# Bias of the aggregate on VectorE, half of each sum folded in place, ranks one group later, in a graph network with experts

## The chip, the core and the metric

One Trainium2 chip, one of its cores. The core has five engines that run their own instruction streams and meet at semaphores: TensorE (PE, with its weight loads as PEld), VectorE (DVE), ScalarE (ACT), GpSimd (POOL) and SyncE (SP), which here only issues transfers. The metric is the device time of one execution, in microseconds (us); lower is better.

## What is computed

Two stages, each a graph layer followed by a mixture-of-experts layer, on 3,125 nodes of 256 features and 53,125 edges. The change lies in the node update of the second graph layer and in the router that follows it. In the reference:

```
m   = relu(concat(h[src], h[dst], edge_attr) @ eW1 + eb1) @ eW2 + eb2
agg = segment_sum(m, dst)
h2  = relu(concat(h, agg) @ nW1 + nb1) @ nW2 + nb2
x   = x + layer_norm(h + h2) * gamma + beta
logits = layer_norm(x) @ Wr + br      # the two best of 8 experts per node
```

The kernel sums relu(...) over the edges of a node first and multiplies by eW2 afterwards. The bias of the second edge layer then enters as (number of edges of the node) times eb2.

## The kernel before

The nodes are 25 tiles of 128. The edge sums of the second graph layer lie in the big on-chip tensor `acc1`, 512 wide. Each tile's sum exists in two parts: one part of it in the right partitions, the other in the opposite half of the partitions. The node update (`update1`, from L1502) is one block in which each engine runs an order written out by hand. `TILES` (L1247) puts the tiles into eight groups: group 0 is tile 0, groups 1 to 5 have four tiles each, groups 6 and 7 have two.

For each group TensorE does, in this order: the aggregate's products, two halves i = 0, 1 of four products each plus one product of eb2 with a diagonal matrix of the node counts (L1613 to L1616); the hidden layer, four blocks f of four products each (L1623 to L1629), and after each block the transposes of one tile of the next group's sums (`turn_sums`, L1576) and the router's work for one tile of the group before (`logits` L1590, `turn_rows` L1585, whose transposes are recorded at L598 and L599); the output products, one set of four per tile (L1647); and `rank` (L1596), which counts how many nodes of the group before go to each expert. Bank 4 of the product memory serves both `turn_sums` and `rank`.

VectorE runs one loop per group, too. It adds the residual to the outputs (`a_sum` L1790), takes statistics, picks the experts of the group before (`read_logits` L1850 and `members` L1855, a chain of some twenty short dependent instructions), turns its ranks into row numbers (`positions` L1897), normalises (`f_centre` L1810, `g_update` L1815, `h_stats` L1821), and makes the router's rows (`l_centre` L1835, `m_rows` L1839). In between it folds the sums two groups ahead (`fold` L1769): SP has moved both parts of a tile's sum into two staging buffers, A and B, by four transfers of 128 KB (`sums_a` L1509, `sums_b` L1516), and VectorE adds B to A. After tile 3 there is one B buffer for all tiles and there are three A buffers. `diagonal` (L1775) writes the diagonal matrix. ScalarE copies the aggregate out of the banks (L1705), applies the relu (L1714), reads the transposed sums (L1675) and rows (L1693) and takes the square roots. GpSimd adds two bias rows per tile (L1727) and scatters the router's rows (L1733), once `positions` has given the row numbers.

SP issues its transfers in one fixed order too; the node rows of the next group (`transposed_rows` L1536, tensor `h_transposed`), the second layer's expert weights (L1533) and two large bias tables (L1527, L1529) stand between the sums.

## Time and profile before

| | |
|---|---|
| median of three runs | 2174.46 us (2171.28 to 2177.73) |
| the profiled execution | 2173.93 us, of which the span is 2172.2 us |
| PE busy | 1914.3 us, 88% |
| DVE busy | 1071.4 us, 49% |
| node update, from 1600 to about 1856 us | 12% of the span |

The span is the time from the first to the last instruction. Busy shares are means over stages with different limits, so the node update is read by itself, from the timeline of its engines. A matmul in fp32 stands in the profile as two records. The number in brackets at a row's end is the idle time of the engine just before it, with what ended it.

### The profile page before, as it was taken

What the parts mean: (1) busy time and instruction counts of PE and PEld (TensorE: products, weight loads), DVE (VectorE), ACT (ScalarE), POOL (GpSimd) and SP (SyncE); (2) the same over time, 40 slices, a digit from 0 to 9 for tenths busy, and PEclk for the clock granted to TensorE, in tenths of its full rate; (3) what the DMA queues carried; (4) which work ended last, traced back from release to release, by engine and by line L of the source; (5) the groups of instructions that cost most, each with busy time, mean ns of one, the idle gap of its engine ahead of it and who ended that gap; (6) DMA issues with size and microseconds to landing.
All of it is one profiled execution on the core that took longest, in us unless ns stands there. A gap on an engine that the chain in (4) does not pass through costs nothing. (4 is left out here: it accounts for less than half of the span.)

```text
span 2172.2 us, 28047 instructions
## 1 busy us (share of the span) xinstructions
PE 1914.3 (88%) x5916; PEld 972.4 (45%) x5917; DVE 1071.4 (49%) x2331; ACT 687.3 (32%) x1176; POOL 1090.9 (50%) x1133
## 2 busy tenths in 40 slices
PE   2899999889887999698999999999969998399992
PEld 2333333333474666444333333333335556266661
DVE  5232323232350000395888888888844565344345
ACT  4333333333452222232333333333322121122220
POOL 3777777777431000352767666677721466512221
PEclk9555555665587999898999999999989999699996
DMA  5333333333434666298888888888866662122215
GB/s 163 103 102 101 101 101 102 103 102 102 160 122 167 264 261 237 85 351 271 250 245 243 247 243 246 243 246 242 245 171 181 151 170 44 39 64 64 63 58 191
DMA packets 185760, 360.86 MB, mean 166 GB/s; under 512 B 38603, under 2 KB 96287, under 8 KB 185303
## 3 DMA queue, kind: packets, MB, share of 16 engines
q0 software_dynamic: 63488, 188.31, 28.5%
q1 hardware_dynamic: 119976, 168.89, 24.9%
q10 hardware_dynamic: 2223, 2.87, 0.5%
q14 instruction: 50, 0.41, 0.1%
q8 instruction: 23, 0.38, 0.1%
HBM read 257.00 MB, written 76.74 MB: 154 GB/s over the span
## 5 line engine op out<-in xcount | busy, mean ns | idle before, releaser
L555 PE MATMUL banks<-SCR 128*128 128x257 f32 x832 | 477.7, 680 | 57.6 <-ACT SCR L515 43.5
L1132 POOL DMA_INDIRECT SCR<-src_proj,src_items x416 | 400.8, 963 | 195.0 <-issue 87.2
L502 POOL DMA_INDIRECT SCR<-h_rows,src_items x416 | 408.9, 983 | 157.5 <-ACT SCR L515 66.7
L1221 PE MATMUL banks<-SCR 128*128 128x512 f32 x832 | 386.8, 608 | 5.0 <-DVE SCR L1182 3.9
L555 PEld LDWEIGHTS banks<-SCR 128*128 128x128 f32 x832 | 198.3, 295 | 336.5 <-ACT SCR L515 335.8
L1166 ACT ACTIVATE SCR<-SCR 128x1024 f32<-128x1024 f32 x208 | 220.0, 1058 | 361.6 <-DVE SCR L1195 361.6
L515 ACT ACTIVATE SCR<-SCR,w_items 128x256 f32<-128x256 f32 x416 | 211.3, 509 | 322.1 <-DMA SCR<-h_rows,src_items 314.8
L541 DVE TENSOR_TENSOR BIG<-BIG,banks 64x257 f32 x208 | 87.4, 420 | 356.4 <-PE banks L555 353.2
L1195 DVE TENSOR_TENSOR SCR<-SCR,banks 128x1024 f32<-128x1024 f32 x208 | 253.8, 1220 | 15.5 <-issue 6.1
L1221 PEld LDWEIGHTS banks<-SCR 128*128 128x128 f32 x832 | 150.3, 190 | 239.3 <-issue 157.8
L1232 PE MATMUL banks<-SCR,zeros 128*64 128x512 f32 x832 | 201.4, 605 | 0.0
L1205 DVE SCALAR_TENSOR_TENSOR BIG<-banks,w_items,BIG 128x512 f32 x208 | 146.6, 746 | 75.4 <-PE banks L1232 75.1
L1495 POOL DMA_INDIRECT choice_out<-SCR,i_ids x56 | 53.5, 955 | 191.4 <-DVE SCR L1472 183.8
L740 DVE TENSOR_TENSOR SCR<-banks,SCR 128x256 f32<-128x256 f32 (+1 forms) x32 | 13.6, 425 | 223.1 <-PE banks L696 223.1
L749 POOL DMA_DIRECT2D expert_out<-SCR x8 | 6.1, 768 | 229.0 <-DVE SCR L740 229.0
L1232 PEld LDWEIGHTS banks<-SCR,zeros 128*64 128x64 f32 x832 | 50.4, 136 | 138.3 <-issue 137.5
L696 PE MATMUL banks<-BIG 128*128 128x256 f32 (+1 forms) x512 | 111.8, 379 | 0.0
L686 PE MATMUL banks<-SCR,BIG 128*128 128x489 f32 x256 | 108.8, 584 | 1.5 <-ACT SCR L714 1.5
L1398 PE MATMUL banks<-BIG,SCR 128*128 x224 | 108.0, 605 | 0.6 <-ACT SCR L1439 0.6
L1415 PE MATMUL banks<-BIG,SCR 128*128 x448 | 105.6, 379 | 0.0
L696 PEld LDWEIGHTS banks<-BIG 128*128 128x128 f32 (+1 forms) x512 | 94.3, 185 | 15.5 <-issue 0.4
L1627 PE MATMUL banks<-SCR 128*128 128x512 f32 (+2 forms) x256 | 94.0, 511 | 6.1 <-ACT SCR L1705 3.7
(287 smaller groups left out, 2068.4 us busy)
## 6 DMA issues: line engine op xcount, KB each, us to landing
expert_in<-zeros SPq DMA_DIRECT2D x61, 512.0 KB, 11.1
BIG<-in_L_ffn_w SPq DMA_DIRECT2D x16, 1024.0 KB, 7.7
SCR<-in_attr_t SPq DMA_DIRECT2D x104, 128.0 KB, 3.3
SCR<-dst_proj SPq DMA_DIRECT2D x104, 128.0 KB, 4.3
BIG<-zeros SPq DMA_DIRECT2D x25, 512.0 KB, 4.2
XTRA<-BIG SPq DMA_DIRECT2D x92, 128.0 KB, 5.8
BIG<-in_L_ffn_W SPq DMA_DIRECT2D x16, 512.0 KB, 5.8
SCR<-expert_in SPq DMA_DIRECT2D x56, 128.0 KB, 2.0
```

The lines of the kernel that those rows point to most:

```text
L502: nc.gpsimd.indirect_dma_start(out=rows0[:, n % R0, :], out_offset=None, in_=H0, in_offset=bass.IndirectOffsetOnAxis(ap=src_items[:, n:n + ...
L515: nc.scalar.activation(msg0[:, q % NMSG, 0:D], rows0[:, q, :], ACT.Copy, scale=w_items[:, ds(m * TPG + t, 1)]).then_inc(b_scaled, 1)
L555: mm = nc.tensor.matmul(BANKS[slot][:, 0:257], S0[:, slot, t * P:(t + 1) * P], msg0[:, (slot * TPG + t) % NMSG, :], start=t == 0, stop=t = ...
L686: m = nc.tensor.matmul(BANKS[2 + f % 4][:, 0:CAP], w1s[a][:, c, f * P:(f + 1) * P], xT[a][:, c, 0:CAP], start=c == 0, stop=c == 1)
L696: m = nc.tensor.matmul(BANKS[6 + s % 2][0:rows_in_slot(s), 0:D], hT[a][:, f, s * P:s * P + rows_in_slot(s)], w2s[a][:, f, :], start=f == 0 ...
L1132: nc.gpsimd.indirect_dma_start(out=f_rows[:, n % R1, :], out_offset=None, in_=PROJ, in_offset=bass.IndirectOffsetOnAxis(ap=src_items[:, n: ...
L1166: nc.scalar.activation(r, r, ACT.Relu).then_inc(f_relu, 1)
L1195: nc.vector.tensor_tensor(f_msg[:, pair, :], f_rows[:, 2 * pair:2 * pair + 2, :].rearrange("p k n -> p (k n)"), PS[:, h * 2 * DM:(h + 1) * ...
L1205: nc.vector.scalar_tensor_tensor(to, BANKS[4 + slot].unsqueeze(1), mask[:, ds(m, 1)], to, ALU.mult, ALU.add).then_inc(f_acc, 1)
L1221: mm = nc.tensor.matmul(BANKS[t], f_cat[:, slot, t * P:(t + 1) * P], f_rhs[:, slot, :], start=True, stop=True)
L1232: mm = nc.tensor.matmul(BANKS[4 + slot][a * WIN:(a + 1) * WIN, :], f_S[:, slot, t * WIN:(t + 1) * WIN], f_msg[:, (slot * 2 + h) % 4, a * D ...
L1398: m = nc.tensor.matmul(BANKS[1 + k % 2][:, 0:H1], i_xT[k % 4][:, c, :], W1s[:, ds(es[k], 1), c * H1:(c + 1) * H1].rearrange("p e h -> p (e ...
```

## The change

Four edits, all in the node update but for one transfer.

1. The product of eb2 with the diagonal is gone. The node counts go to memory once, early, in the first node update (`COUNTS`), and SP reads them back into all partitions, one transfer per group (`degrees_of`). VectorE reads the aggregate from the banks in place of ScalarE and adds counts times bias on the way (`read_agg`): half 0 after `f_centre`, half 1 after `g_update` of the group before.
2. Only the half of a sum that lies in the wrong partitions is moved: two transfers per tile, into one of eight buffers (`SUMS`). The other half is added where it lies, by two additions over 64 partitions each. The expert weights and the two bias tables, which overwrite `acc1`, now wait for the folds; the tables go behind the last sums.
3. `rank` of a group comes one group later on TensorE, behind the aggregate's products, and `positions` follows it on VectorE behind `read_agg`.
4. On TensorE the first two products of hidden blocks 0 and 1 go ahead of the wait for the aggregate. The router's pieces come one block later, the last ones between the output products. VectorE takes two tiles' outputs, not one, ahead of `members`.

```diff
+                sp.dma_start(COUNTS.rearrange("(t p) -> p t", p=P), CNT[:], allow_slow_non_contiguous=True).then_inc(c_saved, 16)
...
+        SUMS = [EDGE[:, k * DM:(k + 1) * DM] for k in range(4)] + [XTRA[:, n % 4 * DM:(n % 4 + 1) * DM] for n in range(4, NT)]
...
-                def sums_a(n):
-                    if n >= len(SUM_A):
-                        sp.wait_ge(g_T, n - len(SUM_A) + 1)
-                    to = SUM_A[n % len(SUM_A)]
-                    sp.dma_start(to[0:WIN, :], acc1[0:WIN, 2 * n, :]).then_inc(a_in[n % len(SUM_A)], 16)
-                    sp.dma_start(to[WIN:P, :], acc1[WIN:P, 2 * n + 1, :]).then_inc(a_in[n % len(SUM_A)], 16)
-
-                def sums_b(n):
-                    if n > 4:
-                        sp.wait_ge(v_fold, n)
-                    sp.dma_start(SUM_B[n][0:WIN, :], acc1[WIN:P, 2 * n, :]).then_inc(b_in[n % 4 if n < 4 else 4], 16)
-                    sp.dma_start(SUM_B[n][WIN:P, :], acc1[0:WIN, 2 * n + 1, :]).then_inc(b_in[n % 4 if n < 4 else 4], 16)
...
+                def sums(n):
+                    if n >= 8:
+                        sp.wait_ge(g_T, n - 3)
+                    landed = sums_in[n if n < 4 else 4 + n % 4]
+                    sp.dma_start(SUMS[n][0:WIN, :], acc1[WIN:P, 2 * n, :]).then_inc(landed, 16)
+                    sp.dma_start(SUMS[n][WIN:P, :], acc1[0:WIN, 2 * n + 1, :]).then_inc(landed, 16)
+                    if n >= 6 and n % 2 == 0 and n // 2 - 3 < E:
+                        expert_weights(n // 2 - 3)
 
                 def expert_weights(e):
 
+                    sp.wait_ge(v_fold, 4 * e + 4)
...
+                def degrees_of(g):
+                    if g > 1:
+                        sp.wait_ge(v_gt, 2 * g - 2)
+                    t, k = TILES[g][0], len(TILES[g])
+                    sp.dma_start(degrees[g % 2][:, 0:k * P], COUNTS[t * P:(t + k) * P].partition_broadcast(P)).then_inc(n_in[g % 2], 16)
...
+                sums(4)
                 for g in range(2, LAST + 1):
                     n = first_of(g)
                     for k, m in enumerate(TILES[g]):
-                        sums_a(m)
                         if k == 1:
                             transposed_rows(g - 1)
-                        sums_b(m)
+                            degrees_of(g)
+                        sums(m)
                 transposed_rows(LAST)
+                sp.wait_ge(v_fold, 2 * 22)
+                sp.dma_start(b1r, io["L1_ffn_b1"].rearrange("e h -> (e h)").partition_broadcast(P).rearrange("p (e h) -> p e h", e=E)).then_inc(h_big, 16)
...
-                    pe.wait_ge(v_fold, n + 1)
+                    pe.wait_ge(v_fold, 2 * n + 2)
...
-                    pe.wait_ge(v_diag, g + 1)
                     if g:
                         pe.wait_ge(s_xt, first_of(g - 1))
                     for i in range(2):
                         for c in range(4):
-                            nc.tensor.matmul(BANKS[i][:, 0:w], eW2s[:, c, i * P:(i + 1) * P], AT[:, c, 0:w], start=c == 0, stop=False)
-                        nc.tensor.matmul(BANKS[i][:, 0:w], eb2s[:, i * P:(i + 1) * P], diags[g % 2][:, 0:w], start=False, stop=True).then_inc(g_agg, 1)
+                            m = nc.tensor.matmul(BANKS[i][:, 0:w], eW2s[:, c, i * P:(i + 1) * P], AT[:, c, 0:w], start=c == 0, stop=c == 3)
+                        m.then_inc(g_agg, 1)
                         if i == 0 and g and len(TILES[g - 1]) > 2:
                             pe.wait_ge(v_y, first_of(g - 1) + 3)
                     if g == 0:
                         pe.wait_ge(v_w, 48)
-                    pe.wait_ge(s_gt, 2 * g + 2)
                     pe.wait_ge(ht_in, 16 * end_of(g))
+
+                    def hidden(f, cs):
+                        for c in cs:
+                            m = nc.tensor.matmul(BANKS[2 + f % 2][:, 0:w], nW1s[:, c, f * P:(f + 1) * P], (HT if c < 2 else GT)[:, c % 2, 0:w],
+                                                 start=c == 0, stop=c == 3)
+                        return m
+
+                    def router(s):
+                        if s == 1 and g == 1:
+                            pe.wait_ge(r_w, 112)
+                        if s == 2 and g > 1:
+                            pe.wait_ge(v_lg, g - 1)
+                        if 2 <= s < len(behind) + 2:
+                            logits(behind[s - 2], s - 2)
+                        if 1 <= s < len(behind) + 1:
+                            turn_rows(behind[s - 1])
+                    if g > 1:
+                        rank(g - 2)
+                    hidden(0, (0, 1))
+                    hidden(1, (0, 1))
+                    pe.wait_ge(v_gt, 2 * g + 2)
                     for f in range(4):
                         if 4 * g + f >= 2:
                             pe.wait_ge(s_relu, 4 * g + f - 1)
-                        for c in range(4):
-                            m = nc.tensor.matmul(BANKS[2 + f % 2][:, 0:w], nW1s[:, c, f * P:(f + 1) * P], (HT if c < 2 else GT)[:, c % 2, 0:w],
-                                                 start=c == 0, stop=c == 3)
-                        m.then_inc(g_hid, 1)
+                        hidden(f, (2, 3) if f < 2 else range(4)).then_inc(g_hid, 1)
                         if f < len(ahead):
                             turn_sums(ahead[f], g + 1)
-                        if f == 0 and g == 1:
-                            pe.wait_ge(r_w, 112)
-                        if f == 1 and g > 1:
-                            pe.wait_ge(v_lg, g - 1)
-                        if 0 < f <= len(behind):
-                            logits(behind[f - 1], f - 1)
-                        if f < len(behind):
-                            turn_rows(behind[f])
+                        router(f)
                     pe.wait_ge(s_relu, 4 * g + 4)
                     for k, n in enumerate(tiles):
                         if k == 3:
@@ -1646,10 +1651,9 @@
                         for f in range(4):
                             m = nc.tensor.matmul(BANKS[OUT_BANKS[k]][:, 0:D], HID[:, f, k * P:(k + 1) * P], nW2s[:, f, :], start=f == 0, stop=f == 3)
                         m.then_inc(g_out, 1)
-                        if k == 0 and len(behind) == 4:
-                            logits(behind[3], 3)
-                    if g:
-                        rank(g - 1)
+                        if k < 2:
+                            router(4 + k)
+                rank(LAST - 1)
...
-                    for i in range(2):
-                        if g and i == 0:
-                            deviations(g - 1)
-                            act.wait_ge(g_hid, 4 * g)
-                        act.wait_ge(g_agg, 2 * g + (i + 1))
-                        nc.scalar.activation(GT[:, i, 0:w], BANKS[i][:, 0:w], ACT.Copy).then_inc(s_gt, 1)
                     if g:
+                        deviations(g - 1)
...
-                        if f < len(behind):
-                            read_rows(behind[f])
+                        if 1 <= f < len(behind) + 1:
+                            read_rows(behind[f - 1])
+                    if len(behind) == 4:
+                        read_rows(behind[3])
...
-                    dve.wait_ge(a_in[n % len(SUM_A)], 32 * (n // len(SUM_A) + 1))
-                    dve.wait_ge(b_in[n if n < 4 else 4], 32 if n < 4 else 32 * (n - 3))
-                    a = SUM_A[n % len(SUM_A)]
-                    nc.vector.tensor_tensor(a, a, SUM_B[n], ALU.add).then_inc(v_fold, 1)
-
-                def diagonal(g):
-                    t, k = TILES[g], len(TILES[g])
-                    if g > 1:
-                        dve.wait_ge(g_agg, 2 * g - 2)
-                    nc.vector.tensor_tensor(diags[g % 2][:, 0:k * P].rearrange("p (k n) -> p k n", n=P),
-                                            ident[:].unsqueeze(1).to_broadcast([P, k, P]),
-                                            CNT[:, t[0]:t[0] + k].unsqueeze(2).to_broadcast([P, k, P]), ALU.mult).then_inc(v_diag, 1)
+                    dve.wait_ge(sums_in[n if n < 4 else 4 + n % 4], 32 if n < 4 else 32 * (n // 4))
+                    for a in range(2):
+                        half = slice(a * WIN, (a + 1) * WIN)
+                        nc.vector.tensor_tensor(SUMS[n][half, :], SUMS[n][half, :], acc1[half, 2 * n + a, :], ALU.add).then_inc(v_fold, 1)
+
+                def read_agg(g, i):
+                    w = len(TILES[g]) * P
+                    if i == 0:
+                        dve.wait_ge(n_in[g % 2], 16 * (g // 2 + 1))
+                        if g:
+                            dve.wait_ge(g_hid, 4 * g)
+                    dve.wait_ge(g_agg, 2 * g + (i + 1))
+                    nc.vector.scalar_tensor_tensor(GT[:, i, 0:w], degrees[g % 2][:, 0:w], eb2s[:, i:i + 1], BANKS[i][:, 0:w], ALU.mult, ALU.add).then_inc(v_gt, 1)
...
-                    for step in (f_centre, lambda n: g_update(n, g), h_stats, i_aggregate):
+                    for n in TILES[g]:
+                        f_centre(n)
+                    if g < LAST:
+                        read_agg(g + 1, 0)
+                    for n in TILES[g]:
+                        g_update(n, g)
+                    if g < LAST:
+                        read_agg(g + 1, 1)
+                    if g:
+                        positions(g - 1)
+                    for step in (h_stats, i_aggregate):
...
+                fold(1)
+                dve.wait_ge(u_w, 32)
+                read_agg(0, 0)
+                read_agg(0, 1)
+                for n in TILES[1][1:]:
...
-                    outputs(g, (0,))
+                    outputs(g, range(len(tiles))[:2])
                     if g:
                         read_logits(g - 1)
                         members(g - 1)
-                    outputs(g, range(1, len(tiles)))
-                    if g:
-                        positions(g - 1)
+                    outputs(g, range(len(tiles))[2:])```

The order of TensorE's instructions in a four-tile group, from behind the output products of the group before up to the second hidden block. L1601 and L1602 are `rank`, L1615 and L1616 the aggregate, L1627 the hidden layer, L1582 `turn_sums`. Before:

```order
L1601 MATMUL banks<-w_items,upto 128x32 [waits u_sumsT_read,a_hn]
L1602 MATMUL banks<-src_items,ones 128x32
L1615 MATMUL banks<-SCR 128x512 [waits u_rowsT_read,u_diag,u_sumsT_read]
L1615 MATMUL banks<-SCR 128x512 x3
L1616 MATMUL banks<-SCR 128x512
L1615 MATMUL banks<-SCR 128x512 [waits u_y]
L1615 MATMUL banks<-SCR 128x512 x3
L1616 MATMUL banks<-SCR 128x512
L1627 MATMUL banks<-SCR 128x512 [waits u_relu,u_hT_in,u_agg_read]
L1627 MATMUL banks<-SCR 128x512 x3
L1582 MATMUL banks<-ident,XTRA 128x128 [waits a_st,u_sumsT_read,u_folded]
```

After, the same place; the lines are now L1597 and L1598 (`rank`), L1610 (aggregate), L1620 (hidden layer), L1578 (`turn_sums`), L599 and L600 (`turn_rows`):

```order
L1610 MATMUL banks<-SCR 128x512 [waits u_rowsT_read,u_sumsT_read]
L1610 MATMUL banks<-SCR 128x512 x3
L1610 MATMUL banks<-SCR 128x512 [waits u_y]
L1610 MATMUL banks<-SCR 128x512 x3
L1597 MATMUL banks<-w_items,upto 128x32 [waits u_sumsT_read,a_hn,u_hT_in]
L1598 MATMUL banks<-src_items,ones 128x32
L1620 MATMUL banks<-SCR 128x512 x4
L1620 MATMUL banks<-SCR 128x512 [waits u_relu,u_agg_read]
L1620 MATMUL banks<-SCR 128x512
L1578 MATMUL banks<-ident,XTRA 128x128 [waits a_st,u_sumsT_read,u_folded]
L1620 MATMUL banks<-SCR 128x512 [waits u_relu]
L1620 MATMUL banks<-SCR 128x512
```

`rank` moved from ahead of the aggregate to behind it, the two L1616 are gone, and four hidden products stand ahead of the wait for the aggregate's copy (`u_agg_read`).

The order of VectorE's instructions in a four-tile group, from the reciprocal of `e_invert` to the second fold. L1813 is `f_centre`, L1819 `g_update`, L1823 and L1827 statistics, L1773 `fold`, L1837 `l_centre`, L1848 `m_rows`. Before:

```order
L1808 RECIPROCAL key_items<-key_items 128x4
L1813 SCALAR_TENSOR_TENSOR SCR<-SCR,key_items 128x256 x4
L1819 SCALAR_TENSOR_TENSOR X<-SCR,key_items,X 128x256 x4
L1823 BN_STATS key_items<-X 128x6 x4
L1827 BN_AGGR key_items<-key_items 128x2 x4
L1773 TENSOR_TENSOR XTRA<-XTRA 128x512
L1837 SCALAR_TENSOR_TENSOR SCR<-X,key_items,zeros 128x256 x4
L1833 RECIPROCAL key_items<-key_items 128x4
L1848 SCALAR_TENSOR_TENSOR EDGE<-SCR,key_items,zeros 128x256 x4
L1773 TENSOR_TENSOR XTRA<-XTRA 128x512
```

After. L1783 is `read_agg`, L1774 `fold`, L1815 and L1821 the old L1813 and L1819; L1904 is the first of the seven instructions of `positions`, which are left out here but for it and the last:

```order
L1810 RECIPROCAL key_items<-key_items 128x4
L1815 SCALAR_TENSOR_TENSOR SCR<-SCR,key_items 128x256 x4
L1783 SCALAR_TENSOR_TENSOR SCR<-SCR,banks 128x512
L1821 SCALAR_TENSOR_TENSOR X<-SCR,key_items,X 128x256 x4
L1783 SCALAR_TENSOR_TENSOR SCR<-SCR,banks 128x512
L1904 TENSOR_TENSOR src_items<-banks,zeros 128x32
...
L1911 CAST from<-src_items 128x4
L1825 BN_STATS key_items<-X 128x6 x4
L1829 BN_AGGR key_items<-key_items 128x2 x4
L1774 TENSOR_TENSOR XTRA<-XTRA,BIG 64x512 x2
```

Two reads of the aggregate and `positions`, which stood ahead of L1808, now stand ahead of the first fold, and each fold is two instructions.

## Rows read from the trace of the kernel before

**Rows 1.** Windows: one per group; then PE, PEld, DVE, ACT, POOL busy, PEclk, DMA share, GB/s.

```profile
1600.00:1626.71 26.71, 11.12 (x73) 10.28 (x74) 6.70 (x23) 5.70 (x11) 3.48 (x5) 0.69 0.89 226
1626.71:1657.25 30.54, 28.25 (x83) 14.48 (x83) 7.30 (x17) 6.81 (x14) 3.87 (x6) 0.95 0.86 241
1657.25:1691.81 34.56, 33.87 (x125) 20.01 (x126) 20.24 (x70) 7.32 (x16) 10.59 (x12) 1.00 0.41 96
1691.81:1728.00 36.19, 34.70 (x131) 20.24 (x129) 21.43 (x73) 7.73 (x17) 19.28 (x22) 1.00 0.65 174
1728.00:1763.58 35.58, 34.48 (x131) 20.33 (x130) 21.48 (x73) 7.44 (x17) 21.41 (x24) 1.00 0.68 171
1763.58:1798.60 35.02, 33.76 (x123) 19.47 (x121) 20.09 (x71) 6.91 (x16) 21.79 (x25) 1.00 0.53 132
1798.60:1829.07 30.47, 25.84 (x120) 21.58 (x120) 18.10 (x69) 5.75 (x14) 18.17 (x19) 0.89 0.24 53
1829.07:1853.36 24.29, 19.35 (x90) 15.99 (x89) 11.48 (x48) 4.18 (x11) 15.53 (x18) 0.93 0.26 55
```

**Rows 2.** Timeline of PE, group 4: start us, us, engine, line, count, [idle before <- releaser].

```profile
1735.92 0.41 PE L1601 MATMUL banks<-w_items,upto 128*128 128x32 f32 x2 [0.41 <-DVEq L71]
...
1736.39 3.68 PE L1615 MATMUL banks<-SCR 128*128 128x512 f32 x8
...
1745.91 3.70 PE L1627 MATMUL banks<-SCR 128*128 128x512 f32 x8 [0.69 <-ACT SCR L1705]
1749.45 0.60 PE L1582 MATMUL banks<-ident,XTRA 128*128 128x128 f32 x4
...
1750.10 3.60 PE L1627 MATMUL banks<-SCR 128*128 128x512 f32 x8
```

**Rows 3.** Timeline of DVE in the same stretch, the loop of group 3.

```profile
1729.93 0.42 DVE L1794 TENSOR_TENSOR SCR<-SCR,banks 128x256 f32<-128x256 f32 x1 [2.50 <-PE banks L1647]
...
1730.94 0.16 DVE L1853 TENSOR_TENSOR w_items<-banks,zeros 128x32 f32<-128x32 f32 x1
...
1736.04 1.08 DVE L1794 TENSOR_TENSOR SCR<-SCR,banks 128x256 f32<-128x256 f32 x3 [0.23 <-DVE src_items L1893]
...
1738.25 0.16 DVE L1902 TENSOR_TENSOR src_items<-banks,zeros 128x32 f32<-128x32 f32 x1
...
1740.18 1.64 DVE L1813 SCALAR_TENSOR_TENSOR SCR<-SCR,key_items 128x256 f32<-128x256 f32 x4
...
1744.93 0.65 DVE L1773 TENSOR_TENSOR XTRA<-XTRA 128x512 f32<-128x512 f32 x1
...
1747.29 1.67 DVE L1848 SCALAR_TENSOR_TENSOR EDGE<-SCR,key_items,zeros 128x256 f32<-128x256 f32 x4
```

**Rows 4.** Timeline of DVE in the two edge stages: half-partition additions, and reads of banks.

```profile
301.11 0.87 DVE L541 TENSOR_TENSOR BIG<-BIG,banks 64x257 f32 x2 [3.95 <-PE banks L555]
302.02 0.69 DVE L486 TENSOR_TENSOR SCR<-iota,key_items 128x512 f32<-128x512 f32 x1
...
1204.53 1.41 DVE L1205 SCALAR_TENSOR_TENSOR BIG<-banks,w_items,BIG 128x512 f32 x2 [0.79 <-PE banks L1232]
```

**Rows 5.** Timeline of PE at the start: group 0's last fold, group 1's first hidden product.

```profile
1625.92 0.99 PE L1582 MATMUL banks<-ident,XTRA 128*128 128x128 f32 x4 [3.43 <-DVE XTRA L1773]
...
1640.51 3.67 PE L1627 MATMUL banks<-SCR 128*128 128x512 f32 x8 [1.94 <-issue]
```

**Rows 6.** Timeline of PE in groups 6 and 7.

```profile
1816.33 0.66 PE L1582 MATMUL banks<-ident,XTRA 128*128 128x128 f32 x4 [2.21 <-DVE XTRA L1773]
...
1837.14 0.41 PE L1601 MATMUL banks<-w_items,upto 128*128 128x32 f32 x2 [3.90 <-DVEq L71]
...
1837.61 3.66 PE L1615 MATMUL banks<-SCR 128*128 128x256 f32 x8
```

**Rows 7.** Waits of SP's own queue, 505 to 660 us; and an issue from the page's list.

```profile
SPq L911 <- PE banks L599: 15.6, 1, 15.6
...
i_ids<-expert_ids SPq DMA_DIRECT2D x56, 0.5 KB, 2.0
```

More of the change, by code:

```diff
@@ L782, in landed @@
                 sp.sem_inc(e_landed, 1)
+            sp.wait_ge(c_saved, 16)
             sp.wait_ge(d_y, NS * E + 2 * NS + 1)
@@ L1254, in build @@
         HS = [SCR[:, 6144 + k * D:6144 + (k + 1) * D] for k in range(4)]
-        diags = [SCR[:, 7168 + k * GW:7168 + (k + 1) * GW] for k in range(2)]
+        degrees = [SCR[:, 7168 + k * GW:7168 + (k + 1) * GW] for k in range(2)]
         eW2s = SCR[:, 8192:9216].rearrange("p (c n) -> p c n", n=D)
@@ L1286, in build @@
         tile_expert, tile_row = (sb(n, [1, T1], i32) for n in ("tile_expert", "tile_row"))
-        a_in, b_in = ([phase_sem(f"u_sums_{n}_in{k}") for k in range(c)] for n, c in (("a", 3), ("b", 5)))
+        sums_in = [phase_sem(f"u_sums_in{k}") for k in range(8)]
         ht_in, u_w, v_w, h_big = (phase_sem("u_" + n) for n in ("hT_in", "agg_weights", "node_weights", "expert_weights"))
@@ L1291, in build @@
             "sumsT", "agg", "hidden", "out", "rowsT", "logits", "ranks"))
[L1292 to L1295 removed]
+        s_at, s_relu, s_std1, s_std2, s_xt = (phase_sem("u_" + n) for n in (
+            "sumsT_read", "relu", "std1", "std2", "rowsT_read"))
+        (v_fold, v_gt, v_h, v_y, v_st1, v_mv1, v_rs1, v_t1, v_x, v_st2, v_mv2, v_rs2, v_t2, v_xn) = (phase_sem("u_" + n) for n in (
+            "folded", "agg_read", "h", "y", "y_stats", "y_aggr", "y_rstd", "y_centred", "x", "x_stats", "x_aggr", "x_rstd", "x_centred", "rows"))
         v_lg, v_mem, v_pos, v_st, v_tab = (phase_sem("u_" + n) for n in ("logits_read", "members", "positions", "route_steps", "table_steps"))
@@ L1301, in build @@
         p_nb, p_bet = phase_sem("u_nb2_added"), phase_sem("u_beta_added")
+        n_in = [phase_sem(f"u_degrees_in{k}") for k in range(2)]
         q_done = [phase_sem(f"u_scattered{k}") for k in range(len(XN))]
@@ L1969, in _ @@
                         members(g - 1)
-                    outputs(g, range(1, len(tiles)))
-                    if g:
-                        positions(g - 1)
+                    outputs(g, range(len(tiles))[2:])
                     updated(g)
```

50 lines of the change are left out of this document (14 added, 36 removed).

## The prediction

> **What bounds the kernel now.** I read the page's list of lines first: most of the time lies in stages that the change doesn't touch. So I cut the node update into windows that each begin with one group's output products and end where the next group's begin [rows 1]. Their lengths are the periods: 30.54, 34.56, 36.19, 35.58, 35.02, 30.47 and 24.29 us. In the long ones PE is busy for over 93% of the time and its granted clock is 1.00; VectorE is busy for 60%. PE is the bound, and an edit is worth what it takes off PE's row, unless VectorE's answers then come too late.
>
> In PE's timeline of group 4 [rows 2] a matmul of 512 columns is two records, 0.43 us apart ((3.60 - 0.60) / 7), so the aggregate's twenty records take 8.6 us and a hidden block 3.44. PE idles 0.41 us ahead of `rank` and about 0.9 us ahead of the hidden layer (1736.39 + 20 x 0.43 is 1745.0, the next record starts at 1745.91). VectorE's timeline [rows 3] gives the other side. I count from the start of the output products, here 1728.00: first output added at 1.93, `read_logits` 2.94, the other outputs 8.04, `positions` 10.25, `f_centre` 12.18, first fold 16.93, `m_rows` 19.29. All is early today: PE first asks for the folded tile at 21.45 (1749.45).
>
> **The start.** PE waits 3.43 us for the last fold of group 0's stretch [rows 5], in a window where the DMA share is 0.89 [rows 1]. By then 18 pieces of 128 KB of sums had been asked for; now it is 10, with 0.3 MB of counts more and 0.1 MB of bias less: some 0.85 MB less at 226 GB/s, 3.8 us. With that fold in time, the output products start about 4.3 us earlier (3.43, and 0.9 from an earlier first sum). In the next window goes the HT wait of 1.94 us [rows 5], since the node rows no longer stand behind single-buffered sums and expert weights; the two bias products (4 records, 1.72); and about 1.5 us of low clock behind the 3.43 us wait (the window's clock is 0.95 [rows 1]). Together -5.2. Sum at the start: -9.5; if the DMAs give only half of it, -4.5.
>
> **A four-tile group by PE's row.** The bias products go (-1.72), the 0.9 us ahead of the hidden layer are filled with its first products, `rank` no longer waits (-0.41): -3.0, a period of 32.6 from 35.58.
>
> **The same group by VectorE's row.** The second output is ready at 4.28, because router work of 0.6 us now stands between the output products; with statistics `read_logits` comes at 5.45, not 2.94. `members` keeps its 5.10, so the remaining two outputs start at 10.55 and are done at 12.13. The square root was hidden behind `positions`; now it stands open, and `f_centre` starts at 12.65. The two reads of the aggregate: a read of 512 columns from the banks took 0.67 us start to start (1.41 for two, [rows 4]), so 1.34. `positions` keeps its 1.8 (10.25 to 12.18 less a reciprocal) and stands after them; PE's `rank` is ready near 15.7, no wait. The first fold starts at 20.6.
>
> A fold is now two additions over 64 partitions. Bounds: a full fold has 0.65 us [rows 3], so two that overlap a little, as the reads do, cost 1.2; or they don't overlap at all. The half additions of the first edge stage took 0.87 us for two of 0.42, and the next instruction started after their end [rows 4]; by that a pair of 512 columns is 2 x 0.69 + 0.04, 1.4 us. I take 1.4. The Trainium skill says why this row, and not the full fold, is the right one: "VectorE: DVE Perf Modes", section "Two Vector instructions with no wait between them", has an instruction that starts in another quadrant of partitions than the one before held until all earlier ones have finished. The trace agrees (0.87 for two of 0.42); with folds that overlap the group would be 0.4 us shorter.
>
> So the first fold ends at 22.0, `l_centre` and reciprocal take 1.8 (1744.93 to 1747.29 less the fold), `m_rows` 1.67, and the second fold ends at 26.9. PE on its side: output products and router pieces to 7.9, aggregate to 14.8, `rank` to 15.25, the four early products to 18.7, the rest of block 0 to 20.4. There it needs the first fold: waits 1.6 us. Block 1 ends at 24.2, and there it needs the second fold: waits 2.7 us. From 26.9: four transposes 0.44, `turn_rows` 0.22, blocks 2 and 3 (6.88) and 2.1 of transposes, router pieces and relu. Next output products at 36.5. The fold that was covered is the bound.
>
> Against the periods: 36.19 to 36.5 (+0.35), 35.58 to 36.5 (+0.95), 35.02 to 35.9 (+0.9), and the second window, where one tile is ranked, +0.4. Bounds of this chain: reads and half folds at 0.95 each (the longest full fold) would add 1.5 us per group, unheld folds take 0.4 off.
>
> **Waits and PE's clock.** Waits of 3.43 and 3.90 us were each followed by matmuls at the low level: eight records of 256 columns took 3.66 us after the latter [rows 6], where full clock gives 1.9. Behind the 1.94 us wait eight of 512 took 3.67, full clock [rows 5]. The new waits of 2.7 us lie between. A fall costs about 1.9 us. I count one fall in the four groups: +1.9; none and four are the bounds.
>
> **The short groups.** Group 6 has blocks of 256 columns, so PE arrives early: today it waits 2.21 us for the fold [rows 6]. Its transposes start 17.7 us into the window; by the chain above (reads of 256 columns) the first fold ends at 21.5 and the second at 26.3, where the second transposes started at 23.8. With `turn_rows` behind them, +2.9. In the last window the 3.90 us wait for `members` stood ahead of the aggregate [rows 6]; now the aggregate fills it, and the rows of the router become the limit at 17.1: 22.4 us for 24.3, -1.9. Behind group 7 VectorE's chain alone counts: `members` 2.6 later, one output no longer behind it (-1.0), and GpSimd's bias rows now stand behind scatters that start 3.6 us later: +1.6.
>
> **Elsewhere.** The counts go out as 3,200 pieces of 4 bytes. SP idles 15.6 us at that place [rows 7]; because it waits for PE's transposes before the next weights. A transfer of 128 such pieces landed in 2.0 us, so 25 of them, if one after the other, in 50. Nothing of the update reads them for 1000 us, only the weights queue behind them. I take 0, bound +10. The bias tables at the end have 40 us until use.
>
> **Sum.** -4.3 - 5.2 + 0.4 + 0.35 + 0.95 + 0.9 + 2.9 - 1.9 + 1.6 = -4.3; +1.9 for the clock, -2.4. From the profiled execution's 2173.93 us that is 2171.5. The median shown is 0.5 us above that execution, so it would be 0.14% under the median.
>
> **Rivals.**
> 1. *VectorE is in time.* Then the four-tile groups take 32.6: 3.9 less, four times, and the losses in group 6 and by the clock go: 2151. For it: VectorE is busy for only 60% [rows 1]. Against: the second fold would have to come 2.7 us earlier than its instructions add up to. Half of it gives 2161.
> 2. *PE's clock falls in every group.* The place is the second fold's wait, the price 1.9 us each time, and it decides from waits of somewhat over 2 us. Three more falls than I count, +5.7, with reads or folds 0.5 us slower in six groups, +3: 2180, slower than before. For it: waits of 2.21 us and a second one after it in group 6 left a window clock of 0.89 [rows 1]. Against: 1.94 us left it alone, and most of each group is dense.
> 3. *The start gives half.* The weights, which haven't changed, set the first products, and the expert weights still compete: +4.8, 2176.
> 4. *The counts' small pieces hold up a queue*: up to +10, 2181. The Trainium skill, "DMA: Bandwidth & Descriptors", section "Specifications", puts the least size for full rate at 512 bytes; no row here has such a transfer, so it only makes me name this case.
>
> **How the numbers follow.** Forecast 0.45 (its own range 2166 to 2177), rival 1 0.20, rival 2 0.17, rival 3 0.13, rival 4 0.05. Range 2160 to 2181. A change under 0.3%, 6.5 us, can't be told from none here: against 2174.46, faster means under 2168, slower over 2181. Rival 1 and a fifth to a quarter of the forecast are faster, 0.31; most of the forecast and rival 3 are the same, 0.50; half or more of rivals 2 and 4, and what I haven't seen, slower, 0.19.
>
> **What would show it.** In the profile after: the first output products of the update near 1622, not 1626.7; the hidden layer of group 1 without a wait; periods near 36.5 in the middle, with PE idle ahead of `turn_sums`, released by VectorE's fold (L1774), once 1.6 and once 2.7 us; pairs of half folds of 1.4 us; no wait for the aggregate's copy; the update over some 4 us earlier. The prediction is wrong if the middle periods are under 34 (VectorE was in time), if PEclk there is under 0.95 in all groups, or if the stages before 1600 us shift.

## The result, and the profile after

The changed kernel takes 2181.12 us, the median of twelve runs (2176.93 to 2184.38); the kernel before takes 2176.63 in twelve (2171.28 to 2181.02). The ratio is 1.0024, 95% interval 1.0015 to 1.0033: slower by a quarter of a per cent. Forecast were 2171.5 us and "a little faster", with a range of 2160 to 2181. The time is just outside, the sign is wrong. 2.2 us of the distance lie in the reference, whose median was 2174.46 when the forecast was made; the rest is the kernel's. "After" means the changed kernel from here on.

The windows of the update, cut at the first output products of each group as in [rows 1] (same columns), kernel after. A window has the number of the group at whose output products it ends: the first row is the start, the second window 1, and windows 2 to 5 are the long ones, called those of four tiles.

```profile
1600.00:1626.23 26.23, 13.17 (x69) 12.04 (x69) 10.21 (x28) 5.14 (x9) 5.40 (x7) 0.56 0.70 188
1626.23:1651.58 25.35, 25.01 (x79) 12.89 (x78) 11.26 (x22) 5.73 (x12) 2.92 (x4) 1.00 0.65 156
1651.58:1688.21 36.63, 33.40 (x115) 19.19 (x115) 25.59 (x75) 6.18 (x13) 11.43 (x12) 0.95 0.45 115
1688.21:1726.42 38.21, 34.35 (x126) 20.42 (x125) 29.50 (x78) 6.61 (x15) 16.11 (x19) 0.96 0.51 131
1726.42:1764.43 38.01, 32.89 (x126) 19.49 (x125) 29.52 (x78) 6.86 (x15) 21.55 (x24) 1.00 0.66 135
1764.43:1800.42 35.99, 31.95 (x118) 18.71 (x117) 21.37 (x74) 6.01 (x14) 20.47 (x24) 1.00 0.23 59
1800.42:1834.59 34.17, 25.85 (x117) 21.30 (x117) 20.13 (x72) 4.88 (x12) 19.60 (x22) 0.85 0.16 51
1834.59:1857.50 22.91, 20.31 (x92) 17.37 (x91) 11.88 (x50) 3.92 (x10) 11.77 (x14) 0.85 0.85 173
```

The first output products stand at 1626.23, not near 1622. Window 1 is 5.2 us shorter, as forecast. The next three are 2.0 to 2.4 us longer than before, and two of them, at 0.95 and 0.96, have a lower granted clock. DVE's busy time rose from 21 to 29.5 us in windows 3 and 4, more than the added instructions explain. PE's timeline in group 4 shows the two waits that were forecast (1.6 and 2.7 us), and a third:

```profile
1748.83 0.66 PE L1578 MATMUL banks<-ident,XTRA 128*128 128x128 f32 x4 [1.81 <-DVE XTRA L1774]
...
1753.65 0.66 PE L1578 MATMUL banks<-ident,XTRA 128*128 128x128 f32 x4 [2.44 <-DVE XTRA L1774]
...
1763.32 0.66 PE L1578 MATMUL banks<-ident,XTRA 128*128 128x128 f32 x4 [0.87 <-DVE XTRA L1774]
```

VectorE and GpSimd in the same stretch, where [rows 3] shows one fold of 0.65 us:

```profile
1752.19 1.40 DVE L1774 TENSOR_TENSOR XTRA<-XTRA,BIG 64x512 f32<-64x512 f32 x2
...
1754.98 8.28 DVE L1774 TENSOR_TENSOR XTRA<-XTRA,BIG 64x512 f32<-64x512 f32 x4
...
1756.50 0.74 POOL L1731 TENSOR_TENSOR SCR<-SCR,src_items 128x256 f32<-128x256 f32 x1
...
1761.28 0.71 POOL L1732 TENSOR_TENSOR X<-X,w_items 128x256 f32<-128x256 f32 x1
```

A pair of half folds takes 1.40 us, as forecast. Four of them, 2.8 us, took 8.28: one half fold lasted 6.2 us (the longest of L1774, shown at e6) and ended about when the last of GpSimd's eight additions did (L1731 and L1732, four tiles). And PE's start, where [rows 5] shows the wait for a fold:

```profile
1617.92 2.93 PE L1620 MATMUL banks<-SCR 128*128 128x128 f32 x12 [3.31 <-DMA SCR<-in_L_gnn_nW]
1620.65 1.06 PE L1578 MATMUL banks<-ident,EDGE 128*128 128x128 f32 x4
```

The first sums are there earlier, but the hidden layer waits 3.31 us for its weights. The clock never rises there: the level granted from 1608 to 1623 us is 0.50 (1.2 GHz), where in the kernel before it is 0.61 in the mean from 1612 to 1617 and 1.00 from 1617 to 1623.

### The profile page after: what moved, and what is told of

It is laid out like the page before. It is cut to its first block and busy times, and to the rows that moved or that the text cites. A ratio compares the mean times of both kernels' runs of the same rounds, so it can differ in the third digit from the quotient of the medians.

```text
span 2177.1 us, 27936 instructions
## 1 busy us (share of the span) xinstructions
PE 1901.1 (87%) x5884; PEld 970.3 (45%) x5885; DVE 1104.2 (51%) x2364; ACT 680.7 (31%) x1160; POOL 1090.2 (50%) x1133
## 5 line engine op out<-in xcount | busy, mean ns | idle before, releaser
L556 PE MATMUL banks<-SCR 128*128 128x257 f32 x832 | 468.0, 669 | 66.6 <-ACT SCR L516 52.8
L1620 PE MATMUL banks<-SCR 128*128 128x512 f32 (+2 forms) x256 | 102.3, 550 | 4.8 <-DMA SCR<-in_L_gnn_nW 3.3
```

Of the source, the lines that this page charges most:

```text
L556: mm = nc.tensor.matmul(BANKS[slot][:, 0:257], S0[:, slot, t * P:(t + 1) * P], msg0[:, (slot * TPG + t) % NMSG, :], start=t == 0, stop=t = ...
```

## The experiments

Two warnings on totals. The update's begin (its first weight transfer) stood anywhere between 1597.8 and 1604.1 us in the profiles below, and from group 7's output products to the end it took 318.8 to 324.4 us. The begin is 1600.2 and 1600.1 in the two profiles without the change (before, e10) and 1601.7 in the mean of the eleven others; no experiment shows whether that is chance.

The second spread has a place. The first product of the second stage's experts comes 44.0 and 44.3 us behind group 7's output products in before and e10, 45.7 and 45.6 in after and e1, 46.3 to 47.0 in e9, e11 and e12, and 47.6 to 49.3 in e2, e4, e5, e6, e7 and e8; from there to the end all thirteen profiles take 273.4 to 275.1 us. In e6, GpSimd issues its last scatters at the same distance from group 7 as in after, but SyncE, which waits for their landing, asks for the first expert's rows 3.5 us later: 37.3 us behind group 7 in after, 40.8 in e6. What delays it is open. First after, then e6:

```profile
1894.78 2.27 SPq L1371 DMA_DIRECT2D SCR<-expert_in  x4
```

```profile
1895.47 2.27 SPq L1371 DMA_DIRECT2D SCR<-expert_in  x4
```

The periods inside the update repeat far better: within 0.2 us for the same kernel. So the mechanism is read from the windows, and the medians say what it is worth. Begin and end of the update in each profile, from its begin to the first output products of group 7:

| kernel | begin | begin to group 7 | periods of windows 1 to 7 | median us |
|---|---|---|---|---|
| before | 1600.2 | 253.2 | 30.5 34.6 36.2 35.6 35.0 30.5 24.3 | 2176.6 |
| after | 1600.3 | 257.2 | 25.4 36.6 38.2 38.0 36.0 34.2 22.9 | 2181.1 |
| e1 | 1602.5 | 257.6 | 25.4 36.6 38.2 38.1 36.0 34.0 22.8 | one run |
| e2 | 1602.6 | 241.1 | 25.4 35.7 33.7 33.7 33.2 31.9 22.4 | 2167.3 |
| e4 | 1601.4 | 254.0 | 25.3 35.4 38.1 38.0 36.0 34.0 22.8 | 2180.6 |
| e5 | 1597.8 | 251.6 | 25.4 35.3 37.6 38.0 36.1 30.7 22.4 | 2175.4 |
| e6 | 1600.6 | 254.0 | 25.4 34.9 36.5 38.5 36.0 34.2 22.9 | 2181.2 |
| e7 | 1601.2 | 238.5 | 25.4 31.9 33.6 34.0 33.4 31.9 22.4 | 2160.0 |
| e8 | 1603.3 | 260.8 | 31.8 35.3 42.0 35.4 35.3 32.4 22.4 | 2186.0 |
| e9 | 1601.6 | 233.3 | 25.4 31.3 32.4 33.0 32.4 29.6 22.2 | 2156.6 |
| e10 | 1600.1 | 253.9 | 33.2 34.6 35.6 35.6 35.0 30.4 24.2 | 2175.4 |
| e11 | 1603.7 | 253.8 | 27.0 35.3 37.6 38.0 36.0 31.9 22.4 | 2183.9 |
| e12 | 1604.1 | 229.2 | 25.3 31.3 32.4 33.0 32.4 28.0 22.1 | 2154.9 |

**e1: the kernel after once more,** no edit.

> The kernel after, unchanged, profiled once more. Its first profile had the granted clock at 0.95 and 0.96 in the second and third window of the update and at 1.00 in the fourth and fifth, with the same 2.44 us wait for the second fold in all four. Theory (the falls follow from the pattern of waits): the same two windows fall again, periods within 0.3 us of 36.6, 38.2, 38.0 and 36.0. Rival (the falls come by chance): other windows fall, and periods differ by 1.7 us. The fourth fold, which took 6.1 us beside GpSimd's eight additions, is again that long in the third and fourth window if the cause is GpSimd, and 0.69 us if it was a disturbance.

2181.82 us in one run. The clock fell to 0.95 and 0.96 in the same two windows, and the long half folds are in the same places. Neither is chance of one profile.

**e2: the folds earlier.** In VectorE's loop (`further` are the tiles two groups ahead):

```diff
+                    for n in further[:1]:
+                        fold(n)
                     outputs(g, range(len(tiles))[:2])
...
                     updated(g)
-                    for n in further[:1]:
+                    for n in further[1:2]:
                         fold(n)
                     router_rows(g)
-                    for n in further[1:2]:
-                        fold(n)
```

> After, with the first of the folds two groups ahead put at the start of VectorE's loop (it idles 3 us there) and the second where the first was. Theory (the lateness of the two folds is what bounds the groups, and what lowers the clock in two of them): the waits of 0.8 to 1.8 and 2.44 us ahead of the transposed sums go, periods 2 to 5 are 32 to 33 us for 36.6, 38.2, 38.0 and 36.0, group 6 is near 29 for 34.2; 20 to 24 us less, 2157 to 2161 us. Rival (VectorE is full): another wait of VectorE takes their place, periods stay over 35, 2175 to 2181. Second rival (the fold at the loop's start stands beside GpSimd's additions, is held for up to 2.7 us, and the outputs of the group come late): half of the gain, 2168.

2167.34 us, ratio to before 0.9964 (0.9951 to 0.9977). The four-tile periods fell by up to 4.5 us, and the two waits for folds are gone from windows 3 to 5 (window 2 keeps one of 1.69 us). It's the second rival's size all the same, for the reason it gave, and another wait came up:

```profile
1718.30 6.87 DVE L1774 TENSOR_TENSOR XTRA<-XTRA,BIG 64x512 f32<-64x512 f32 x2
1725.20 0.42 DVE L1796 TENSOR_TENSOR SCR<-SCR,banks 128x256 f32<-128x256 f32 x1
...
1746.81 0.33 PE L599 MATMUL banks<-ident,EDGE 128*128 128x128 f32 x1 [1.12 <-DVE EDGE L1850]
```

The two half folds at the loop's start took 6.9 us beside GpSimd's additions, so the first output was added 2.7 us after its products began, not 1.9, and PE then waited 1.12 us for the router's first row.

**e5: both folds in a row** where the first was, ahead of the router's rows.

```diff
-                    for n in further[:1]:
+                    for n in further[:2]:
                         fold(n)
                     router_rows(g)
-                    for n in further[1:2]:
-                        fold(n)
```

> After, with the second fold put directly behind the first, ahead of the router's rows. Theory: only the second wait goes (2.44 us in four groups, 2.0 in group 6) and with it the fall of the clock; the first wait of 0.8 to 1.8 stays: periods near 33.5, 34, 34.5 and 33.5, group 6 near 32; 12 to 15 us less, 2166 to 2169. Rival (VectorE is full): the router's rows come 1.4 us later and PE waits for them instead, 2176 to 2181.

2175.44 us, ratio 1.0003 (0.9992 to 1.0015): less than forecast. The wait for the second fold went, but the periods of windows 3 and 4 stayed at 37.6 and 38.0, as something else was late there. The rival had this in part: PE waits for the router's first row.

```profile
1748.43 0.33 PE L599 MATMUL banks<-ident,EDGE 128*128 128x128 f32 x1 [0.93 <-DVE EDGE L1850]
...
1750.77 8.32 DVE L1774 TENSOR_TENSOR XTRA<-XTRA,BIG 64x512 f32<-64x512 f32 x4
...
1759.14 0.66 PE L1578 MATMUL banks<-ident,XTRA 128*128 128x128 f32 x4 [2.21 <-DVE XTRA L1774]
```

The held fold is a bound of its own: PE came earlier and waited 2.21 us for it. Behind this wait the clock fell (window 5 is at 0.95); behind one of 2.22 us in window 3 it didn't.

**e6: third and fourth fold ahead of the rows,** that GpSimd's additions wait for.

```diff
+                    for n in further[2:]:
+                        fold(n)
                     for n in ahead if g else TILES[1][3:]:
                         rows(n)
-                    for n in further[2:]:
-                        fold(n)
```

> After, with the third and fourth fold of each group put ahead of the rows (the centred input of the next group) instead of behind them. GpSimd's additions wait for those rows, so they can't run beside these folds any more. Theory (VectorE and GpSimd hold each other up: one half fold took 6.1 us in the third and in the fourth window, and ended with the last of GpSimd's eight additions): all half folds take 0.69 us, the wait of 0.87 us for the fourth fold goes; about 1 us less in the whole, 2180, since that fold was nearly covered. Rival (the fold waited for its transfer, which the record counts as busy time): a half fold of some 6 us stays in these windows.

2181.17 us, ratio 1.0023 (1.0010 to 1.0036). The durations of the half folds in ns (least, median, longest), first after, then here:

```profile
L1774 DVE TENSOR_TENSOR XTRA<-XTRA,BIG x42: 650/689/6158, 1621.5 to 1826.1; 64x512 f32<-64x512 f32 x42
```

```profile
L1774 DVE TENSOR_TENSOR XTRA<-XTRA,BIG x42: 647/687/1110, 1621.1 to 1823.2; 64x512 f32<-64x512 f32 x42
```

No long one is left. The third and fourth fold stand earlier here, so a late transfer would have held them longer; it was GpSimd. Window 3 has neither a held fold nor a fall of the clock, and window 4 has a fall:

```profile
1686.60:1723.12 36.52, 32.67 (x127) 19.56 (x126) 24.88 (x78) 6.61 (x15) 16.11 (x19) 1.00 0.51 137
1723.12:1761.57 38.45, 34.21 (x126) 20.54 (x125) 24.92 (x78) 6.60 (x15) 23.09 (x26) 0.96 0.69 131
```

The two falls of windows 2 and 3 are one, in window 4, where it took the gain. From its begin to group 7 the profile is 3.2 us shorter than after's, and the experts start 3.2 us later behind it; the median shows no gain at all.

**e7: e6, and the first fold in the gap between the first two outputs;** the second stands where the first was.

```diff
+                    a_sum(tiles[0], 0)
+                    for n in further[:1]:
+                        fold(n)
+                    for k, n in enumerate(tiles[1:2]):
+                        a_sum(n, 1)
...
                     updated(g)
-                    for n in further[:1]:
+                    for n in further[1:2]:
                         fold(n)
```

> As the run before it, and the first fold two groups ahead goes between VectorE's first and second output (an idle gap of 1.9 us), the second where the first was. Theory (the folds' lateness and the held fold are all that separates the groups from PE's own row): periods 3 to 5 of 32.6 to 33.0 us, the router's rows waited for by under 0.4 us; the whole 17 us under after, 2164. Rival (a new wait of VectorE or of a transfer takes their place, as the 1.12 us for the router's rows did when the fold stood at the loop's start): periods of 33.7, 2167.

2159.97 us, ratio 0.9928 (0.9908 to 0.9947), better than forecast. All four-tile windows have a clock of 1.00. The periods of 33.4 to 34.0 were the rival's: PE still waits 1.1 to 1.5 us for the router's first row.

**e9: e7, and one router row finished first.**

```diff
-                    for n in TILES[g]:
-                        l_centre(n)
-                    k_invert(g)
-                    for n in TILES[g]:
-                        m_rows(n, g)
+                    l_centre(first)
+                    k_invert(g)
+                    m_rows(first, g)
+                    for n in rest:
+                        l_centre(n)
+                    for n in rest:
+                        m_rows(n, g)
```

> As e7, and the first of the router's four rows is finished (centred, scaled, written) before the other three are centred. Theory (the wait of 1.13 to 1.5 us for the router's first row is VectorE's chain behind the second fold, 1.25 us of which are the other three rows): the wait is under 0.3 us, periods 3 to 5 near 32.4 to 32.7 us for 33.6, 34.0 and 33.4; 3 to 4 us less than 2160.0, so 2156 to 2157. Rival (another wait behind it, the second fold or a later row): under 1 us, 2159 to 2160.

2156.56 us, ratio 0.9908 (0.9891 to 0.9924). In window 3 PE's busy time is the whole window:

```profile
1685.25:1717.68 32.43, 32.43 (x127) 19.63 (x125) 24.16 (x78) 6.42 (x15) 14.61 (x17) 1.00 0.72 154
```

That is the 32.6 us that the prediction had worked out for a group by PE's row alone.

**e4: the second node weight later,** asked for behind the first read of sums and waited for ahead of the output products.

```diff
-                act.dma_start(nW2s, io["L1_gnn_nW2"].rearrange("(c p) n -> p c n", p=P)).then_inc(v_w, 16)
...
                 read_sums(0, 0)
+                act.dma_start(nW2s, io["L1_gnn_nW2"].rearrange("(c p) n -> p c n", p=P)).then_inc(r_w2, 16)
...
-                        pe.wait_ge(v_w, 48)
+                        pe.wait_ge(v_w, 32)
...
+                    if g == 0:
+                        pe.wait_ge(r_w2, 16)
                     for k, n in enumerate(tiles):
```

> After, with the second node weight (0.5 MB) asked for only when the first sums are read, and waited for ahead of the output products; the first hidden product waits for the first weight alone. Theory (at the start PE waits for the weights, which share the transfers with everything else, and then runs at the low clock): the first hidden product starts 2 to 2.5 us earlier than 1617.9, the wait of 3.31 us is near 1, the first output products are at 1623 to 1624 for 1626.2, the whole 2 to 3 us shorter, 2178 to 2179. Rival (the weight's landing is set by its own issue and size): the wait stays at 3.3, 2181.

2180.63 us, ratio 1.0026 (1.0015 to 1.0037): not to be told from after, against 2178 to 2179 expected. In the profile the hidden layer starts 15.6 us after the update's begin (17.6 and 18.6 in the two profiles of after), and the output products at 24.5 (25.9 and 26.6). In the eight profiles that ask for the weights as after does and fold half sums, the output products stand 25.1 to 27.0 us behind the begin, 26.0 in the mean; in e4 and e12 24.5 and 24.8. So the weights did hold the start, and moving one of them gives about 1.3 us. The wait is 2.45 us, not near 1, and the last fold was late next:

```profile
1617.00 2.37 PE L1621 MATMUL banks<-SCR 128*128 128x128 f32 x12 [2.45 <-DMA zeros<-in_nb_col]
...
1625.44 0.66 PE L1579 MATMUL banks<-ident,XTRA 128*128 128x128 f32 x4 [1.49 <-DVE XTRA L1777]
```

**e12: e9 and e4 together.**

> As the run before it, with the later second node weight of e4 as well. Theory: the output products of the first group come 1.5 us earlier after the update's begin, all else as in the run before; 1.5 us less than it, 2154.5 to 2155.5. Rival: the start is not on the path that the folds now leave, no difference.

2154.90 us, ratio 0.9901 (0.9880 to 0.9922): the fastest, a full per cent under the kernel before and 26 us under after. Against e9 the difference of 1.7 us is within the spread of either.

**e8: the second edit undone,** so four transfers and one full fold per tile, all else as after.

```diff
-                        sums(m)
+                        sums_a(m)
+                        if k == 1:
+                            transposed_rows(g - 1)
+                            degrees_of(g)
+                        sums_b(m)
...
+                    a = SUM_A[n % len(SUM_A)]
+                    nc.vector.tensor_tensor(a, a, SUM_B[n], ALU.add).then_inc(v_fold, 1)
```

> After, with the second edit undone: both parts of each tile's sum are moved by four transfers, one fold over 128 partitions. Theory (in the middle the half folds cost more than the transfers save): two folds of 0.69 us for 1.4 take 1.5 us off each period of four tiles and the clock falls go; the start is slower by 1 to 2 us and the next window has its wait for the node rows again: 2175 to 2178. Rival (the transfers are the limit once VectorE is late): the folds wait for their landing, periods stay at 36 to 38 and the start is lost as well, 2183.

2185.95 us, ratio 1.0049 (1.0031 to 1.0067): the rival's size, and not its periods of 36 to 38. One window took 42.0 us:

```profile
1729.31 1.07 DVE L1791 TENSOR_TENSOR XTRA<-XTRA 128x512 f32<-128x512 f32 x1 [6.34 <-DMA XTRA<-BIG]
```

PE waited 4.40 us for that fold. So the half folds, though each pair costs twice a full fold, are worth having as a whole. But not in every window: the full folds lose 6.4 us in window 1 (31.8 for 25.4, where PE waits 2.85 us for node rows) and 3.8 in window 3, at a clock of 0.92. In windows 2, 4 and 5 they are 1.3, 2.6 and 0.7 us shorter than after, at a clock of 1.00, which is what the theory said. Half folds at the start and full ones behind it weren't tried.

**e10: the kernel before, with the store of the counts alone.**

```diff
                 sp.wait_ge(c_cnt, 1)
+                sp.dma_start(COUNTS.rearrange("(t p) -> p t", p=P), CNT[:], allow_slow_non_contiguous=True).then_inc(c_saved, 16)
```

> The kernel before, with nothing but the store of the node counts added (3,200 pieces of 4 bytes in the first update) and the wait of the second projection for it. Theory (the store is hidden): no difference from before within 0.1%, the stage up to 1600 us as long as before. Rival (the small pieces hold up the weights queued behind them): 1.5 to 10 us slower, and the weights behind the store land later.

2175.36 us, ratio 1.0001 (0.9987 to 1.0015), update's begin at 1600.1. The store is hidden. Its window 1 is 33.2 us for 30.5 in before, as PE waits 4.34 us there for 1.94 ahead of the first hidden product: with these transfers that window varies by more than the later ones.

**e11: two matmuls of 480 columns ahead of the wait for the second fold,** in after.

```diff
+                        if f == 1 and 1 <= g <= 4:
+                            for k in range(2):
+                                nc.tensor.matmul(BANKS[5][:, 4 * E:512], ident[:], eW2s.rearrange("p c n -> p (c n)")[:, 0:512 - 4 * E], start=True, stop=True)
                         if f < len(ahead):
                             turn_sums(ahead[f], g + 1)
```

> After, with two more matmuls of 480 columns (1.7 us, their result is never read) ahead of the wait for the second fold in the groups of four tiles. PE idles 0.7 us there instead of 2.44, while the fold comes no earlier. Theory (the idle time of PE is what the clock falls after): no fall in the windows of four tiles, periods 34.9, 36.5, 37.8 and 36.0 for 36.6, 38.2, 38.0 and 36.0; 3.4 us less, 2177 to 2178. Rival (the falls have another cause, a lower average of work or chance): windows at 0.95 or 0.96 remain, 2181.

The windows of four tiles, 2 to 5 (the added work stands in 1 to 4):

```profile
1656.22:1691.56 35.34, 33.54 (x119) 19.29 (x119) 25.59 (x75) 6.39 (x13) 11.15 (x12) 1.00 0.44 119
1691.56:1729.19 37.63, 34.49 (x130) 20.24 (x129) 29.50 (x78) 6.85 (x15) 16.14 (x19) 1.00 0.58 136
1729.19:1767.18 37.99, 34.50 (x130) 20.24 (x129) 29.50 (x78) 6.82 (x15) 21.82 (x25) 1.00 0.76 132
1767.18:1803.18 36.00, 31.95 (x118) 18.71 (x117) 21.39 (x74) 6.01 (x14) 20.47 (x24) 1.00 0.25 60
```

No fall in any; the fold of the sums came no earlier (PE still waited 0.83 us behind the added work). This speaks for idle time as what the clock falls after. It isn't proof: the wait of 2.44 us was followed by a fall in 6 of 12 cases in windows 2 to 4 (after, e1, e4, e6), the shorter one in none of 3, each in one profile. Two terms came out otherwise than expected. Window 3 is 37.6, not 36.5, because the held fold is still there: it was hidden behind the slower PE, and now shows. And the median is 2183.93 us, ratio 1.0031 (1.0016 to 1.0045), against 2177 to 2178 expected. The added matmuls cost 1.6 us in window 1, where nothing was waited for; the profile's update is still 3.4 us shorter than after's. Why the median doesn't follow is open. In e4 and e6 too the profiled update is 3.2 us shorter and the median is not, and there the later start of the experts takes it back; so what a fall of the clock costs is shown for the windows and not for the whole.

## Why the prediction was wrong, step by step

- **The start** (forecast -4.3 us up to the first output products): the step that failed. It took the 3.43 us wait for a fold [rows 5] as what bound the start, and went by the total of bytes. The fold did come in time, and that wait is gone. But PE's chain there begins at the landing of the node weights, at 1617.19 before and 1617.92 after, and a row of before says so, which the prediction left out:

```profile
1617.19 1.16 PE L1627 MATMUL banks<-SCR 128*128 128x128 f32 x8 [0.46 <-DMA SCR<-in_L_gnn_nW]
```

  The aggregate, 2 us earlier, only lengthened this wait to 3.31 us. Behind it PE, at a clock of 0.50 until 1623 us, took 8.3 us to the output products, where before it took 6.1 without the fold's wait. So -3.4 for the fold, +0.7 for the weights and +2.2 behind them, at the low level, leave -0.5. From begin to the first output products before and e10 take 26.5 and 25.2 us, after and e1 25.9 and 26.6: nothing gained. e4 and e12 show the weights as the bound, with about 1.3 us to be had. Rival 3 blamed these weights, and still gave half of the gain.
- **Window 1** (-5.2): right, 25.35 us. Over the start and window 1 together after takes 51.3 us where before and e10 take 57.1 and 58.5.
- **The chain of VectorE in four-tile groups**: right. Without a fall or a held fold windows 2 and 3 are 34.92 and 36.52 us (e6) for forecast 35.0 and 36.5; window 5 is 35.99 for 35.9. Waits of 1.4 to 1.8 and 2.44 us stand for 1.6 and 2.7. Reads of the aggregate took 0.74 us, pairs of half folds 1.40. Each pair is twice one half fold of 0.69, as the prediction took it.
- **The clock** (one fall, +1.9): mis-sized. There were two, in windows 2 and 3, at 1.7 us each (36.63 for 34.92, 38.21 for 36.52). The forecast left this open between none and four; rival 2 had the place right, the price nearly (1.9), and a time of 2180, which is near by luck: it has four falls and slower folds where there were two falls, a lost start and a held fold. Rival 4 has 2181, and e10 rules its cause out. e11 supports the cause of the falls.
- **The held fold**: missing from the forecast. VectorE's last two folds were taken as covered, at their own length. Alone it costs 1.1 us, seen in window 3 of e11 (37.63, for 36.52 in e6). In after the fall covered it in window 3; in window 4 (38.0 for 36.5) PE waits 0.87 us for it. The other 0.4 us there is a longer first wait (1.81 us for 1.42 in window 3), which e6 has without a held fold (1.80) and whose cause is open.
- **Group 6** (+2.9): +3.7, of which 2.3 us for another reason: the clock was 0.85; at 0.95 in e11, with the same waits for folds, the window is 31.9 us, +1.4. The **last window** (-1.9) gave -1.4, the **tail** +1.6 as forecast (router rows 16.07 us after the output products of group 7 for 14.47; the experts' first product 45.7 for 44.0).
- **Counts** (0): right, e10.
- Sum: forecast up to the output products of group 7 was -4.0 us with the fall, found was +4.1. Of the 8.1 us, 3.8 are the start, 1.5 the falls beyond the one counted, 1.5 window 4, 1.3 the short groups. That is one profile of each; e1 and e10 repeat the difference (257.2 and 257.6 us from the begin, for 253.2 and 253.9), and the medians differ by 4.5 us.

So rival 1, VectorE in time, didn't come about in the order of this change, yet another order gives it: e9 has its period of 32.4 us.

## What to carry to other kernels

Before a wait is priced as a gain, find the wait that stands just before it on the same engine: the one that is nearly closed today (0.46 us for the weights) is the bound of tomorrow. When work is moved onto an engine that is 60% busy, put what others wait for ahead of what they don't, and look for gaps that the engine has anyway; the same instructions in another order (e9) were worth almost 25 us here. Keep VectorE's additions of two on-chip operands from standing beside a run of GpSimd's additions.

## What the runs showed of the hardware

- VectorE's half fold reads two on-chip tensors, and so do GpSimd's additions. When the fold was at the head as a run of eight additions began, it stayed for the whole run, 6.2 us for 0.69 (after, e1, e2, e4, e5, e11); in e6, e7, e9 and e12 none is over 1.11. Before, a fold that came in the middle of such a run took 0.95 us, and one addition of GpSimd's 1.17 for 0.72; they took turns:

```profile
1754.48 0.95 DVE L1773 TENSOR_TENSOR XTRA<-XTRA 128x512 f32<-128x512 f32 x1 [0.88 <-DMA XTRA<-BIG]
1754.84 1.17 POOL L1730 TENSOR_TENSOR SCR<-SCR,src_items 128x256 f32<-128x256 f32 x1
```

  The Trainium skill, "SBUF — State Buffer", section "SBUF: two separate sides", has VectorE and GpSimd share a pair of ports, which one holds as a lock for a whole instruction while the other is fully blocked. The trace agrees that they exclude each other; it differs in length, since here eight instructions of GpSimd went by. What decides between turns and the whole run stays open.
- The same wait of 2.44 us was followed by a fall of the clock in windows 2 and 3 of after and e1, 3 alone of e4, 4 alone of e6, and in window 5 of none. In e6 eight matmuls of 512 columns behind it took 4.52 us, in after 5.29 (window 2), for 3.60 at the full 2.4 GHz. With 0.83 us of it idle (e11), none fell; in e5 one of two waits of 2.2 us was followed by a fall.
